# Group 0's tap sums moved to TensorE, x plus beta of the last batch made early, and every engine's queue rewritten

## The chip, the core and the metric

The kernel is one program on one core of a Trainium2 chip. Its time is device microseconds (us) from one launch; the runs shown are three executions, and the profile is one more. Engines in this text: PE (TensorE), DVE (VectorE), ACT (ScalarE), GpSimd (POOL in the rows), SP (SyncE, which issues most DMAs).

## The reference

x has 4 batches of 1024 rows with 256 features (B, T, D = 4, 1024, 256). Everything is fp32 in the reference.

```python
xn = layernorm(x)                                   # no gamma, no beta
# attention part
u = gelu(xn); n = u / |u|                           # rows of unit length
ema_sim = n @ (ema / |ema|)
seq_sim = max over earlier rows s < t of n[t].n[s]  # row 0 takes ema_sim
gate = 1 - alpha + alpha * exp(-tau * (w * seq_sim + (1 - w) * ema_sim))
attn = u * gate
# ffn part, 9 experts, one picked per row
xm = k[0]*xn[t-1] + k[1]*xn[t] + k[2]*xn[t+1]       # per feature: the three taps
h = xm @ W1[p] + b1[p]
e = argmax(tanh(xm @ Wo1 + bo1) @ Wo2 + bo2)
y = h[e] @ W2[e] + b2[e]
ffn = layernorm(xn + y) * gamma + beta
out = x + attn + ffn
```

## The kernel before

Rows lie on partitions in tiles t of 128, eight to a batch n; batch n has two groups of 512 rows, numbered G = 2n and 2n + 1 through the whole kernel (0 to 7). The whole x is in `x_sb`, the result is built up in `out_sb`. Each engine runs a fixed list of steps. The list is written out by hand: `TURNS` gives each instance of a step a turn, and `order` sorts an engine's steps by it. Nothing is reordered at run time, and an instruction that waits holds up all behind it on its engine.

The steps, by what they do. **Rows:** `row_stats`, `variance`, `invert` (rstd as a power on GpSimd), `shift`, then `norm` writes the normalised tile into `xn_st` (DVE in batch 0, ACT later). **Turned rows:** `transpose` on PE, `keep_x` on ACT copies the tile into `xnT` (features on partitions, one column of padding at each end). **Taps:** for each chunk c of 512 columns and 128 features (four to a batch, two to a group), `tap0` on ACT writes k[0] times the columns into `mixt`, and `tap1` and `tap2` on DVE add the other two; `mix_hi` (ACT) and `mix_lo` (GpSimd) split the sum into two fp16 parts in `xmT`. **Similarity:** `gelu`, `square`, `invert_ss`, `unit`, `unit_turn` (PE), `unit_hi`, `unit_lo`, then `sim` (PE) and `sim_max` (DVE) for twelve pieces of a batch's triangle; `familiar`, `exponent` and `gate` give the gate. **Experts:** `router`, `tanh`, `scores`, `argmax` (six DVE instructions), `pick`, `keep_pick`; SP stores the one-hot rows (`share`) and loads them back spread over partitions (`fetch`, `fetch_tail`); `hidden` q = 1 to 4 on PE, `masked` on DVE, `high` (ACT) and `low` (GpSimd) split the result into fp16 parts, `expert` (PE) sums a tile's result over all experts. **End of a row tile:** `residual` (DVE), `z_square`, `z_var`, `z_invert`, `z_shift`, `affine`, `times_gamma`, `plus_beta`; `gated` adds gate times gelu to x, and `final` adds the two. The weights are scaled by their maxima before they are split (`tap_scale`, `w1_max` to `w1_low_b`, `w2_mean` to `w2_low`); simP, hP and shortP are PSUM banks, and four short banks go round among transposes, turns, scores, picks and experts (`SHORT`).

For the last group (G = 7) the end is other than for the rest: DVE multiplies by gamma into `unit_st`, GpSimd's `plus_beta` adds beta not to z but to x, into the free `xn_st`, and `gated` takes that sum in place of x:

```python
if G == LAST_G:
    pool.wait_ge(affine_loaded, 16 * len(affine_loads))
    pool.wait_ge(tx_done, NT * B)
    pool.wait_ge(gelu_done, NT * B)
    nc.gpsimd.tensor_tensor(in_row(xn_st[:, i]), x_sb[:, b, t], bet[:, :], ALU.add).then_inc(beta_in, 1)
```

## Time and profile before

| what | value |
|---|---|
| median of 3 runs | 240.51 us (238.38 to 241.29) |
| the profiled execution | 238.35 us, span 236.6 us |
| mean granted TensorE clock | 0.935 |
| busy: PE, DVE, ACT, GpSimd | 196.4, 193.4, 165.5, 164.0 us |
| share of the chain that ended last: PE, ACT, DVE, GpSimd | 65%, 10%, 10%, 5% |

The span runs from the first to the last instruction; 1.75 us of the profiled execution lie around it. Busy times leave out waits and DMA issues. The granted clock is a share of 2.4 GHz, so 0.5 is 1.2 GHz.

### The profile page before, as it was taken

How to read it: one execution, taken by the hardware profiler on the slowest of the kernel's cores; microseconds unless marked ns; L12 is line 12 of the kernel's file. 1: busy time of each engine (PE TensorE's matmuls, PEld its weight loads, DVE VectorE, ACT ScalarE, POOL GpSimd, SP SyncE). 2: the span in 40 equal slices, each digit the busy share in tenths (PEclk: the TensorE clock that was granted, in tenths of full speed). 3: DMA queues.
4: the chain of work that ended last, by engine and by line, in shares of the span. 5: the costliest groups of instructions: out<-in, count | busy, mean ns of one | idle time of the engine just before them, and what ended most of it. 6: DMA issues, size and time to landing. Idle time of an engine off the chain costs nothing.

```text
span 236.6 us, 4469 instructions
## 1 busy us (share of the span) xinstructions
PE 196.4 (83%) x1375; PEld 126.5 (53%) x1375; DVE 193.4 (82%) x491; ACT 165.5 (70%) x430; POOL 164.0 (69%) x186
## 2 busy tenths in 40 slices
PE   0463499579999999997899999999999999993920
PEld 0241345325668457764365676855684954682720
DVE  2978999978978999887968977888888668687475
ACT  1689669989997999999896657786443656054420
POOL 5390458933862468965777867799694976895975
PEclk9998589859999999999799999999999999999795
DMA  6898000400004000160041010442013320420013
GB/s 199 218 319 270 0 0 6 115 0 1 3 27 91 3 0 3 53 153 4 6 111 44 3 44 10 111 141 70 0 47 84 77 89 17 102 93 1 0 52 125
DMA packets 17905, 15.92 MB, mean 67 GB/s; under 512 B 1983, under 2 KB 17882, under 8 KB 17882
## 3 DMA queue, kind: packets, MB, share of 16 engines
q1 hardware_dynamic: 16548, 14.97, 22.2%
q10 hardware_dynamic: 1334, 0.66, 1.2%
q8 instruction: 11, 0.18, 0.3%
q14 instruction: 12, 0.10, 0.1%
HBM read 11.17 MB, written 4.46 MB: 66 GB/s over the span
## 4 chain that ended last, share of the span: by engine, by line
PE 65%; ACT 10%; DVE 10%; POOL 5%; issue 4%; DMA 3%; SPq 2%; POOLq 0%; ACTq 0%; DVEq 0%
PE simP L1396 19%; PE hP L1417 19%; PE shortP L1461 5%; PE shortP L1462 5%; PE shortP L1460 5%; DMA b2s<-in_L_ffn_b 3%; PE shortP L1436 3%; PE shortP L1370 2%; PE shortP L1359 2%; ACT xnT L830 2%; POOL xn_st L738 1%; PE shortP L1457 1%; ACT junk L823 1%; PE shortP L1381 1%; PE shortP L1458 1%
## 5 line engine op out<-in xcount | busy, mean ns | idle before, releaser
L714 POOL TENSOR_TENSOR hl<-hm,hh 128x512 f16<-128x512 f32 x32 | 40.1, 1262 | 23.3 <-ACT hh L896 23.1
L1396 PE MATMUL simP<-uT 128*128 128x512 f16 (+3 forms) x288 | 54.3, 328 | 0.3 <-DVE smax L1138 0.3
L1417 PE MATMUL hP<-xmT,w1h 128*128 128x512 f16 x160 | 44.2, 401 | 2.4 <-ACT h L880 1.7
L1461 PE MATMUL shortP<-w2h,hl 128*128 128x256 f16 x128 | 35.6, 278 | 0.0
L1460 PE MATMUL shortP<-w2h,hh 128*128 128x256 f16 x128 | 35.6, 278 | 0.0
L1462 PE MATMUL shortP<-w2l,hh 128*128 128x256 f16 x128 | 35.5, 278 | 0.0
L1396 PEld LDWEIGHTS simP<-uT 128*128 128x128 f16 x288 | 25.5, 99 | 17.8 <-issue 0.5
L1138 DVE TENSOR_REDUCE smax<-simP 128x1 f32<-128x512 f32 (+3 forms) x48 | 26.0, 549 | 7.2 <-PE simP L1396 6.8
L896 ACT CAST hh<-hm 128x512 f16<-128x512 f32 x32 | 19.3, 614 | 16.1 <-DVE hm L1208 16.0
L703 POOL TENSOR_TENSOR xmT<-mixt,xmT 128x512 f16<-128x512 f32 x16 | 19.9, 1249 | 13.4 <-ACT xmT L866 13.3
L729 POOL TENSOR_TENSOR z<-z,gam 128x256 f32<-128x256 f32 x28 | 22.3, 805 | 9.9 <-ACT z L914 9.8
L1208 DVE SCALAR_TENSOR_TENSOR hm<-hP,b1n,mask_sb 128x512 f32<-128x512 f32 x32 | 23.5, 743 | 6.3 <-PE hP L1417 6.3
L1417 PEld LDWEIGHTS hP<-xmT,w1h 128*128 128x128 f16 x160 | 15.0, 101 | 20.0 <-issue 3.4
L1417 PE MATMUL hP<-xmT,w1l 128*128 128x512 f16 x80 | 25.2, 398 | 0.0
L906 ACT ACTIVATE wide<-z,zmean 128x256 f32<-128x256 f32 x32 | 16.2, 506 | 12.6 <-DVE z L1224 12.4
L1224 DVE SCALAR_TENSOR_TENSOR z<-x_sb,inv,shortP 128x256 f32<-128x256 f32 x32 | 15.2, 475 | 10.9 <-PE shortP L1462 10.7
L1359 PE MATMUL shortP<-ident,xn_st 128*128 128x128 f32 x64 | 13.5, 326 | 12.4 <-DVE xn_st L1096 7.9
L741 POOL TENSOR_TENSOR z<-z,bet 128x256 f32<-128x256 f32 x28 | 21.9, 789 | 0.3
L914 ACT ACTIVATE z<-z,zb,zr 128x256 f32<-128x256 f32 x28 | 15.3, 591 | 2.4 <-DVE zb L1241 2.3
L1359 PEld LDWEIGHTS shortP<-ident,xn_st 128*128 128x128 f32 x64 | 8.6, 162 | 15.5 <-issue 8.8
L721 POOL TENSOR_TENSOR zr<-zve,mhalf 128x4 f32<-128x4 f32 (+1 forms) x11 | 10.9, 989 | 7.8 <-DVE zve L1233 7.8
L1067 DVE BATCH_NORM_STATS2 stats<-x_sb 128x6 f32<-128x256 f32 x32 | 11.8, 412 | 4.3 <-DMA x_sb<-in_L_attn_x 4.3
(182 smaller groups left out, 471.4 us busy)
## 6 DMA issues: line engine op xcount, KB each, us to landing
mask_sb<-onehots SPq DMA_DIRECT2D x16, 256.0 KB, 3.9
out<-out_sb SPq DMA_DIRECT2D x14, 256.0 KB, 2.2
x_sb<-in_L_attn_x SPq DMA_DIRECT2D x3, 1024.0 KB, 9.2
x_sb<-in_L_attn_x SPq DMA_DIRECT2D x4, 256.0 KB, 4.2
w1s<-in_L_ffn_W ACTq DMA_DIRECT2D x1, 576.0 KB, 7.7
w2s<-in_L_ffn_W SPq DMA_DIRECT2D x1, 512.0 KB
tB<-onehots SPq DMA_DIRECT2D x16, 32.0 KB, 2.7
mask<-onehots SPq DMA_DIRECT2D x8, 64.0 KB, 3.7
```

Source lines behind the costliest of these rows:

```text
L703: nc.gpsimd.tensor_tensor(xmT[:, n % 2, KD + k, cols], mixt[:, c], xmT[:, n % 2, k, cols], ALU.subtract).then_inc(xl_done, 1)
L714: nc.gpsimd.tensor_tensor(hl[:, g, q - 1], hm[:, m % 4], hh[:, g, q - 1], ALU.subtract).then_inc(lo_done, 1)
L729: nc.gpsimd.tensor_tensor(z[:, g, i], z[:, g, i], gam[:, :], ALU.mult).then_inc(w_gamma, 1)
L741: nc.gpsimd.tensor_tensor(z[:, g, i], z[:, g, i], bet[:, :], ALU.add).then_inc(w_affine, 1)
L1138: nc.vector.reduce_max(smax[:, t, lo // 4:lo // 4 + 1], simP[q % 2][:, 0:(hi - lo) * P], AX.X).then_inc(sim_free, 1)
L1208: stt(hm[:, m % 4], hP[H % 2][:, :], b1n[:, q - 1:q], mask_sb[:, g, q - 1], ALU.add, ALU.mult).then_inc(hm_done, 1)
L1359: last = nc.tensor.transpose(rows[:, k], xn_st[:, t % 4, k], ident[:, :])
L1396: last = mm(bank[:, 0:w], u[:, i * KD + k, t * P:(t + 1) * P], u[:, j * KD + k, lo * P:hi * P], start=(n == 0), stop=(n == len(terms) - 1))
L1417: last = mm(hP[H % 2][:, :], (w1h, w1l)[i][:, k, cols], xmT[:, b % 2, j * KD + k, g * GW:(g + 1) * GW], start=(n == 0), stop=(n == len(ter ...
L1460: mm(bank, hh[:, g, j, cols], w2h[:, j], start=False, stop=False)
L1461: mm(bank, hl[:, g, j, cols], w2h[:, j], start=False, stop=False)
L1462: last = mm(bank, hh[:, g, j, cols], w2l[:, j], start=False, stop=(j == NJ - 1))
```

## The change

Three things are done, and the whole table `TURNS` is new.

First, the taps of the first group of batch 0 (chunks 0 and 1, `ON_PE` = 2). GpSimd makes six 128x128 fp32 matrices with the scaled tap weights on the diagonal (`tap_diag`), in the part of `out_sb` that belongs to batch 3. PE sums the three taps of a chunk as three fp32 matmuls of 512 columns into a short bank (`tap_sum`). ACT's `tap0` copies the sum from there into `mixt`; `tap1` and `tap2` do nothing for these chunks.

Second, `join_beta` on GpSimd adds beta to x for all eight tiles of batch 3 (G = 6 and 7), into `w2s` and `w1s` once the weights' parts have been made from them. `gated` takes the sum in place of x for the whole of batch 3, and `plus_beta` does nothing there, so `final` of G = 6 waits for `times_gamma` alone.

Third, the order of the steps on each engine and the order of the DMAs on SP.

```diff
 TURNS = dict(
-    tap_max=(25,),
+    tap_max=(21,),
...
+    tap_diag=(5,),
...
+    tap_sum=(12, 13, 0, 0, 0, 0, 0, 0, 0, 0, 0, 0, 0, 0, 0, 0),
...
+    join_beta=(0, 0, 0, 0, 0, 0, 0, 0, 0, 0, 0, 0, 0, 0, 0, 0, 0, 0, 0, 0, 0, 0, 0, 0, 18, 19, 22, 25, 27, 28, 29,
+        31),
...
+    ON_PE = KD
+
+    def summed_on_pe(n, c):
+        return n == 0 and c < ON_PE
...
+        def with_beta(G, i):
+            loaded = w1s.rearrange("p e k m -> p (e k m)") if G == LAST_G else w2s.rearrange("p j d -> p (j d)")
+            return loaded[:, i * D:(i + 1) * D]
...
+        diag = out_sb[:, B - 1, 0:3].rearrange("p a (k q) -> p a k q", k=KD)
...
             def plus_beta(G, i):
                 b, g = divmod(G, NG)
                 t, Y = g * GT + i, GT * G + i
-                if G == LAST_G:
-                    pool.wait_ge(affine_loaded, 16 * len(affine_loads))
-                    pool.wait_ge(tx_done, NT * B)
-                    pool.wait_ge(gelu_done, NT * B)
-                    nc.gpsimd.tensor_tensor(in_row(xn_st[:, i]), x_sb[:, b, t], bet[:, :], ALU.add).then_inc(beta_in, 1)
-                else:
+                if b < B - 1:
                     pool.wait_ge(w_gamma, Y + 1)
                     nc.gpsimd.tensor_tensor(z[:, g, i], z[:, g, i], bet[:, :], ALU.add).then_inc(w_affine, 1)
+
+            def tap_diag():
+                pool.wait_ge(taps_ready, 1)
+                for tap in range(3):
+                    for k in range(KD):
+                        nc.gpsimd.tensor_scalar(diag[:, tap, k], ident[:, :], kmix_s[:, tap, k:k + 1], None,
+                                                ALU.mult).then_inc(diag_ready, 1)
+
+            def join_beta(G, i):
+                b, g = divmod(G, NG)
+                if b == B - 1:
+                    pool.wait_ge(affine_loaded, 16 * len(affine_loads))
+                    pool.wait_ge(x_loaded[b - 1], 16)
+                    if G == LAST_G:
+                        pool.wait_ge(w1_ready, 2)
+                    else:
+                        pool.wait_ge(w2_ready, 1)
+                    nc.gpsimd.tensor_tensor(with_beta(G, i), x_sb[:, b, g * GT + i], bet[:, :],
+                                            ALU.add).then_inc(beta_in, 1)
...
                 need(act, xl_done, CHUNKS * (n - 1) + c + 1)
+                if summed_on_pe(n, c):
+                    act.wait_ge(conv_ready, c + 1)
+                    nc.scalar.copy(mixt[:, c], short("tap_sum", n, c)[:, :]).then_inc(m0_done, 1)
+                    return
...
             def tap1(n, c):
+                if summed_on_pe(n, c):
+                    return
...
                 rest = x_sb[:, b, t]
-                if G == LAST_G:
-                    dve.wait_ge(beta_in, i + 1)
-                    rest = in_row(xn_st[:, i])
+                if b == B - 1:
+                    dve.wait_ge(beta_in, t + 1)
+                    rest = with_beta(G, i)
...
+            def tap_sum(n, c):
+                if not summed_on_pe(n, c):
+                    return
+                h, k = divmod(c, KD)
+                pe.wait_ge(diag_ready, 3 * KD)
+                pe.wait_ge(xe_done, min(NT, GT * (h + 1) + 1))
+                short_free("tap_sum", n, c)
+                for tap in range(3):
+                    last = mm(short("tap_sum", n, c)[:, :], diag[:, tap, k], xnT[:, k, tap + h * GW:tap + (h + 1) * GW],
+                              start=tap == 0, stop=tap == 2)
+                last.then_inc(conv_ready, 1)
```

**GpSimd, the end of the program.** hl is `low`, zr `z_invert`, the rows with bet are `plus_beta` and those with gam `times_gamma`; `out_sb<-out_sb,z` is `final`. Before:

```order
L729 TENSOR_TENSOR z<-z,gam 128x256
L749 TENSOR_TENSOR out_sb<-out_sb,z 128x256
L741 TENSOR_TENSOR z<-z,bet 128x256 x2
L721 TENSOR_TENSOR zr<-zve,mhalf 128x1
L738 TENSOR_TENSOR xn_st<-x_sb,bet 128x256
L749 TENSOR_TENSOR out_sb<-out_sb,z 128x256
L738 TENSOR_TENSOR xn_st<-x_sb,bet 128x256 x2
L721 TENSOR_TENSOR zr<-zve,mhalf 128x1
L738 TENSOR_TENSOR xn_st<-x_sb,bet 128x256
L721 TENSOR_TENSOR zr<-zve,mhalf 128x1 x2
```

Now:

```order
L728 TENSOR_TENSOR hl<-hm,hh 128x512 x2
L735 TENSOR_TENSOR zr<-zve,mhalf 128x4
L728 TENSOR_TENSOR hl<-hm,hh 128x512 x2
L743 TENSOR_TENSOR z<-z,gam 128x256 x4
L735 TENSOR_TENSOR zr<-zve,mhalf 128x1
L780 TENSOR_TENSOR out_sb<-out_sb,z 128x256
L735 TENSOR_TENSOR zr<-zve,mhalf 128x1
L780 TENSOR_TENSOR out_sb<-out_sb,z 128x256
L735 TENSOR_TENSOR zr<-zve,mhalf 128x1 x2
```

The additions of beta (two to z in the third row of the first piece, four to x) are gone, and the powers follow each other with only the two `final` between them.

**DVE, in the first 35 us, around `w1_low_a`** (the two 128x2x64 rows of w1l). The rows on sc and b1n at the start of the first piece are `more_scale`; those on amax, sc and nmean in the second are `w2_scale`; mixt is a tap. Before:

```order
L1067 BN_STATS stats<-x_sb 128x6
L1017 TENSOR_TENSOR sc<-sc 128x1
L1018 TENSOR_TENSOR sc<-sc 128x1
L1019 RECIPROCAL sc<-sc 128x1
L1020 TENSOR_SCALAR b1n<-cols,sc 128x5
L1119 SCALAR_TENSOR_TENSOR mixt<-xnT,kmix_s,mixt 128x512
L1050 SCALAR_TENSOR_TENSOR w1l<-w1s,sc,w1h 128x2x64
L1051 SCALAR_TENSOR_TENSOR w1l<-w1s,sc,w1h 128x2x64
L1057 SCALAR_TENSOR_TENSOR w1l<-w1s,sc,w1h 128x512 x2
L1036 COPY amax<-simP 128x2
```

Now:

```order
L1081 TENSOR_TENSOR sc<-sc 128x1
L1082 RECIPROCAL sc<-sc 128x1
L1083 TENSOR_TENSOR sc<-sc 128x1
L1085 TENSOR_SCALAR nmean<-nmean,sc 128x5
L1086 TENSOR_SCALAR nmean<-nmean,sc 128x1
L1087 TENSOR_SCALAR sc<-sc 128x1
L1164 SCALAR_TENSOR_TENSOR mixt<-xnT,kmix_s,mixt 128x512
L1144 TENSOR_SCALAR ss_b<-ss 128x4
L1127 SCALAR_TENSOR_TENSOR nbias<-mv,rstd 128x8
L1091 SCALAR_TENSOR_TENSOR w1l<-w1s,sc,w1h 128x2x64
L1092 SCALAR_TENSOR_TENSOR w1l<-w1s,sc,w1h 128x2x64
L1156 SCALAR_TENSOR_TENSOR mixt<-xnT,kmix_s,mixt 128x512
```

`w1_low_a` stood behind `more_scale` and one tap, with `w2_scale` behind `w1_low_b`; now `w2_scale` is ahead of it, with a tap, `bound_ss` and `shift` between.

**ACT, in the same stretch, around `tanh`** (the row sT); h is `keep_h8`, w2s, b2s, w2h and b2h are `w2_high`, uT is `unit_hi`, xmT `mix_hi`. Before:

```order
L848 CAST uT<-shortP 128x2x128
L866 CAST xmT<-mixt 128x512
L880 COPY h<-hP 64x512
L873 ACTIVATE sT<-hP,cols,sc 64x512
L791 ACTIVATE w2s<-w2s,nmean,sc 128x256 x5
L793 ACTIVATE b2s<-b2s,nmean,sc 128x256
L796 CAST w2h<-w2s 128x1280
L797 CAST b2h<-b2s 128x256
```

Now:

```order
L808 ACTIVATE w1h<-w1s,sc 128x512 x2
L823 ACTIVATE w2s<-w2s,nmean,sc 128x256 x5
L825 ACTIVATE b2s<-b2s,nmean,sc 128x256
L828 CAST w2h<-w2s 128x1280
L829 CAST b2h<-b2s 128x256
L907 CAST xmT<-mixt 128x512 x2
L914 ACTIVATE sT<-hP,cols,sc 64x512
L882 CAST uT<-shortP 128x2x128
```

`tanh` of group 0 stood ahead of `w2_high`; now it is behind it and behind two `mix_hi`.

On PE, `tap_sum(0,0)` and `tap_sum(0,1)` stand behind `transpose(0,6)`, and `w2_turn` and `unit_turn(0,0)` behind them; and ahead of `hidden(0,3)` there now stand also `sim(0,6)`, `sim(0,7)`, `transpose(2,0)`, `transpose(2,1)` and `unit_turn(0,7)`, which stood behind it.

## Rows read from the trace of the kernel before

**Rows 1.** Busy time by stretch: stretch, its length, busy us (instructions) by engine, PEclk, DMA share, GB/s.
```profile
0.00:49.56 49.56, 26.48 (x133) 15.81 (x134) 41.23 (x154) 37.22 (x103) 28.88 (x49) 0.86 0.45 134
49.56:107.00 57.44, 56.92 (x432) 37.02 (x429) 50.54 (x123) 54.82 (x154) 35.49 (x31) 0.98 0.13 34
107.00:113.10 6.10, 3.61 (x25) 1.88 (x23) 4.79 (x18) 6.10 (x20) 3.90 (x3) 1.00 0.01 4
113.10:118.00 4.90, 4.88 (x18) 1.82 (x19) 4.87 (x9) 4.19 (x10) 3.75 (x5) 0.65 0.03 7
214.80:218.40 3.60, 0.04 (x1) 0.00 (x1) 3.17 (x6) 0.75 (x2) 2.30 (x2) 1.00 0.00 0
...
21.00:22.00 1.00, 0.00 (x0) 0.00 (x0) 0.41 (x2) 1.00 (x3) 0.00 (x0) 0.83 1.04 330
```

**Rows 2.** DVE in order of time, the end: start, us, instruction, [idle before <-releaser].
```profile
226.41 0.48 DVE L1224 SCALAR_TENSOR_TENSOR z<-x_sb,inv,shortP 128x256 f32<-128x256 f32 x1 [0.61 <-PE shortP L1462]
...
228.94 0.86 DVE L1260 SCALAR_TENSOR_TENSOR out_sb<-out_sb,gate,xn_st 128x256 f32<-128x256 f32 x1 [0.44 <-POOL xn_st L738]
...
233.41 1.00 DVE L1272 SCALAR_TENSOR_TENSOR out_sb<-unit_st,zr,out_sb 128x256 f32<-128x256 f32 x2
```

**Rows 3.** GpSimd in order of time, the end.
```profile
227.85 0.99 POOL L738 TENSOR_TENSOR xn_st<-x_sb,bet 128x256 f32<-128x256 f32 x1
...
231.21 0.74 POOL L721 TENSOR_TENSOR zr<-zve,mhalf 128x1 f32<-128x1 f32 x1
231.92 0.72 POOL L738 TENSOR_TENSOR xn_st<-x_sb,bet 128x256 f32<-128x256 f32 x1
```

**Rows 4.** SP's DMA issues for group 0's picks.
```profile
39.85 0.34 SPq L605 DMA_DIRECT2D onehots<-ohT  x1
41.34 0.80 SPq L622 DMA_DIRECT2D tB<-onehots  x2
```

**Rows 5.** GpSimd groups by line and shape: xcount | busy us, mean ns | idle before.
```profile
L696 POOL TENSOR_SCALAR unit_st<-out_sb,rnorm 128x256 f32<-128x256 f32 x8 | 7.4, 934 | 0.2
L643 POOL TENSOR_SCALAR_AFFINE_SELECT ident<-ident 128x128 f32<-128x128 f32 x1 | 0.3, 292 | 0.2 <-POOL not_first L640 0.2
```

**Rows 6.** The line of tap1: duration ns min/median/max, first and last start.
```profile
L1113 DVE SCALAR_TENSOR_TENSOR mixt<-xnT,kmix_s,mixt x16: 723/746/1650, 20.5 to 135.8; 128x512 f32<-128x512 f32 x16
```

**Rows 7.** PE in order of time, 29 to 51 us.
```profile
29.10 1.89 PE L1417 MATMUL hP<-xmT,w1h 128*128 128x512 f16 x4 [0.61 <-DVE w1l L1051]
...
40.01 1.46 PE L1396 MATMUL simP<-uT 128*128 128x512 f16 x6
41.30 0.82 PE L1359 MATMUL shortP<-ident,xn_st 128*128 128x128 f32 x6
41.96 0.22 PE L1396 MATMUL simP<-uT 128*128 128x128 f16 x1
...
49.43 1.46 PE L1417 MATMUL hP<-xmT,w1h 128*128 128x512 f16 x3
```

**Rows 8.** DVE in order of time, 25 to 48 us.
```profile
25.01 0.16 DVE L1008 COPY amax<-simP 128x3 f32<-128x3 f32 x1
...
28.43 0.34 DVE L1050 SCALAR_TENSOR_TENSOR w1l<-w1s,sc,w1h 128x128 f16<-128x128 f32 x1
...
32.72 0.14 DVE L1046 TENSOR_SCALAR sc<-sc 128x1 f32<-128x1 f32 x1
...
47.96 0.74 DVE L1203 SCALAR_TENSOR_TENSOR hm<-h,b1n,mask 64x512 f32<-64x512 f32 x1 [0.72 <-DMA mask<-onehots]
```

**Rows 9.** ACT in order of time, 13 to 40 us.
```profile
13.78 0.19 ACT L785 ACTIVATION_READ_ACCUMULATOR wide<-b2s 128x1 f32 x1
...
32.48 0.77 ACT L873 ACTIVATE sT<-hP,cols,sc 64x512 f32<-64x512 f32 x1
...
37.54 0.40 ACT L797 CAST b2h<-b2s 128x256 f16<-128x256 f32 x1
...
39.27 0.56 ACT L885 CAST ohT<-shortP 32x512 f16<-32x512 f32 x1
```

More of the change, by code:

```diff
@@ L143 @@
[L143 to L150 removed]
+    w2_max=(29,),
@@ new lines @@
+    w2_turn=(14,),
+    w2_top=(43,),
+    w2_spread=(22,),
+    w2_scale=(46,),
+    w2_high=(38,),
+    w2_low=(16,),
+    ema_norm=(27,),
+    ema_pow=(10,),
+    constants=(83,),
+    tap_diag=(5,),
+    row_stats=(1, 2, 4, 5, 6, 7, 10, 12, 30, 31, 32, 33, 34, 35, 36, 37, 56, 57, 58, 62, 64, 65, 66, 68, 75, 76,
+        78, 81, 84, 89, 90, 92),
+    variance=(3, 8, 15, 0, 0, 41, 0, 0, 70, 0, 0, 95),
+    invert=(1, 2, 3, 0, 0, 12, 0, 0, 24, 0, 0, 32),
+    shift=(9, 13, 20, 0, 0, 49, 0, 0, 91, 0, 0, 123),
@@ L168 @@
     argmax="decisions", hidden="pairs", masked="blocks", high="blocks", low="pairs", expert="rows",
[L169 removed]
+    residual="rows", z_square="rows", affine="rows", times_gamma="rows", plus_beta="rows", join_beta="rows", gated="rows", z_var="rows", z_invert="rows",
     final="rows", store="rows",
```

240 lines of the change are left out of this document (121 added, 119 removed).

## The prediction

> **What bounds the kernel now.** Forecast: 236.0 us. I read the busy shares first (the table above): PE and DVE are busy over 80% of the span, and neither is the bound throughout. The busy time by stretch says where the free time lies [rows 1]: in the first 49.56 us PE is busy for 26.5, then almost without a gap until hidden(7,4) ends at 214.8, except at 107 to 113 (3.6 busy of 6.1), after which it runs at clock 0.65 in the mean for 4.9 us. Behind 214.8 there is no PE-bound work but four expert rows. So three places count: when PE gets into its closed stretch, whether 107 to 113 shrinks, and the end. ACT is busy in 54.8 of 57.4 us of the stretch ahead of 107 [rows 1], so there the pace is as much ACT's as PE's.
>
> The last us belong to GpSimd: the last z is summed by DVE at 226.41, but gated(7,0) waits until 228.94 for x plus beta [rows 2], which GpSimd makes four times in between rstd powers [rows 3]; the last final starts in the pair at 233.41 [rows 2] and ends at 234.4, and the last store ends the span 2.2 later.
>
> **The end, changed.** join_beta makes x plus beta of the whole batch 3 early; plus_beta for b = 3 is gone. That takes eight additions of 128x256 off GpSimd's last 20 us. What is late next is read from DVE's new order behind the last residual (start 226.41, 0.48 long): times_gamma twice, final(7,1), z_var(7,3), final(7,2), times_gamma, final(7,3). At 0.45 to 0.5 each [rows 2] and 0.2 for the variance, z_var starts 1.8 behind the residual's start, the power on GpSimd needs 0.1 and 0.7 (it stands at 231.21, ahead of the last addition [rows 3]) and is back at +2.6; the last final starts then and ends at +3.1. Before it ended at 234.4 - 226.4 = +8.0. **The end gives 4.9 us.** Cover: final(6,3) now stands ahead of the last powers on GpSimd, but its inputs are there before the last residual; if it did stand in the way it would cost one addition, 0.7. Ahead of it, expert(7,0) waits for the last low in an idle of 3.6 us [rows 1]. By the new order I walk that gap to 3.3 with one hidden step more on its near side; I take 0.4 less, bounds -1 to +1.
>
> **The eight additions where they now stand.** GpSimd does them between mix_lo(0,2) and low(0,1). At 0.7 each [rows 3] they are 5.6 us. Walked in order, GpSimd starts low(0,1) no earlier than 53.7, while high(0,1) that feeds it comes at about 58, so they cost nothing if mix_hi(1,0) and norm(2,0), which need mix_lo(1,0) and invert(2,2), come no earlier than I get (about 51). Without that cover up to 3 us. They also stand beside DVE's tap steps, which take 0.72 alone and up to 1.65 [rows 6]. The Trainium skill (SBUF — State Buffer, Who interferes with whom) says that a DVE instruction with two SBUF inputs and a GpSimd instruction that reads SBUF exclude each other, the second waiting out the first. By that rule four taps of batch 1 could be held 0.7 each, and the masks of group 0 would be met up to 1 us later; it speaks against the change, and I keep it in the range.
>
> **The taps of group 0.** Removed: two tap0 on ACT, two tap1 and two tap2 on DVE, 4 x 0.73 = 2.9 us of DVE [rows 6]. Added: six diagonal matrices on GpSimd, six fp32 matmuls of 512 columns, two copies on ACT for the two tap0.
> The diagonals (128x128, scalar per partition) are not in the trace: the same form at 128x256 takes 0.934, an affine select of 128x128 takes 0.292 [rows 5]; I take 0.55, half the data and a fixed part, bounds 0.29 and 0.93. tap_scale moves ahead of ema_norm and the maxima; walking DVE's new order with its old durations gives the scaled taps at 13.1, so all six stand at 16.4 (bounds 14.9 to 18.7).
> The fp32 matmul: a 128x128 fp32 pass takes 0.11 (six start 41.30, the next matmul 41.96) [rows 7], a matmul here is two records, so one of 512 columns is 2 x 4 x 0.11 = 0.88 and six are 5.3; a bound above is the half clock, 10.6, and below one record each, 2.6.
> They start when keep_x(0,4) is through: behind w2_mean, which ends at 13.97 [rows 9], ACT now has three gelu, three squares and five copies, 3.7 to 3.9, so at 17.9, with the diagonals there. tap_sum(0,1) ends at 23.2.
>
> **What waits for them.** PE's unit_turn(0,0) stands behind both; so does unit_hi(0,0) on ACT and, on DVE, unit_lo(0,0), which is ahead of variance(1,2) and w1_scale. DVE gets to unit_lo at about 21.1 and is released at 24.25: the 2.9 us saved turn into a wait. w1_scale starts at 25.35, before 25.01 [rows 8]. Then the new order has w2_top, more_scale, tap1(0,2), all of w2_scale (ten short instructions, 1.6 us; the last of them was the row at 32.72), tap2(0,2) and shift ahead of w1_low_a: 1.3 + 4.1 later it starts at 30.75, before 28.43 [rows 8]. router(0) starts at 31.4 instead of 29.10 [rows 7].
> On ACT w2_high (33.28 to 37.9 [rows 9], 4.6 us) and two mix_hi now stand ahead of tanh(0): released by w2_scale at 29.9, it pushes tanh to 35.9, before 32.48 [rows 9]. argmax(0,*) is spread among row statistics, and keep_pick(0) stands behind 20 steps of batch 1 on ACT, 8.7 us at their usual lengths from 36.9 on: 45.6, before 39.27 [rows 9]. From the share to the first masked step took 39.85 to 47.96, 8.1 us [rows 4, 8]; fetch now goes ahead of fetch_tail, which saves that one's 0.80 [rows 4]. Masks at 53.5, hidden(0,3) at 55.0, before 49.43 [rows 7]: +5.6.
> PE meanwhile has done more: sim(0,6), sim(0,7), transpose(2,0), (2,1) and unit_turn(0,7) now stand ahead of hidden(0,3). Six matmuls of 512 columns take 1.3 [rows 7], sim(0,7) with 256 columns half of that, three pairs of turns 0.22 each: 2.7. **So PE enters its closed stretch with a lag of 2.9 us.** But ACT does not lag: it has 11 us of batch 1 and 2 steps ahead of high(0,0), and its idle time by 50 us comes out the same as before (12 us). Since ACT sets the pace up to 107, the lag is partly met where PE waited anyway: 2.5 us idle at 107 to 113 and 2.0 lost at half clock behind it [rows 1]. I take 2.0 of the 2.9, bounds 0 and 4.5; left +0.9.
>
> **Sum**, on the profiled execution (238.35 us for a span of 236.6): +0.9 - 0.4 - 4.9 = -4.4, that is 233.95, a ratio of 0.9815. The runs' median is 240.51, 0.9% above the profiled one, so as a median 236.0. A time within 2% of 240.51 (235.7 to 245.3) can't be told from no change, and the forecast lies at that border.
>
> **Rivals.**
> A. The middle improves with the new queues: all of the idle and slow clock at 107 to 118 goes (4.5 of 2.9, so -1.6), and the end gives its 4.9 and 1.0: 238.35 - 7.5 = 230.9, median 232.9. For it: ACT has its batch 2 steps earlier, and nothing else holds PE there. Against it: ACT's own work is the same. The lower bound of the tap sums ends here too: at 2.6 instead of 5.3 the head comes 2.7 earlier, the lag is nil, and the median 233. Chance 0.25.
> B. The lag is carried whole: 238.35 + 2.9 - 5.3 = 235.95, median 238.1. For it: from 118 to 214.8 PE is the bound without a gap. Chance 0.22.
> C. Slower: the tap sums run at half clock. Before, the clock fell in the us after 21, in which PE did nothing [rows 1]. If it falls before 18, the six matmuls take 10.6, w1_scale, tanh and the masks come 5.3 later, and with nothing absorbed the time is 238.35 + 2.9 + 5.3 - 4.9 = 241.65, median 243.8. It decides from 2 us of extra delay, since the end gives 4.9 against 2.9. Against it: PE is busy from 15.9 to the sums' start. The Trainium skill (TensorE: Matmul & The Clock Gate, What's actually happening) says the slow clock is the default and activity releases it; by that a dense run of six long matmuls would lift it, and the 10.6 would not be reached. Chance 0.12.
> D. The additions are not hidden at 38 to 54 and come back there, so that the masks' steps and low(0,*) are late by 3: 237, median 239.1. Chance 0.08.
> The forecast itself has 0.33.
>
> **Range and chances.** The likeliest case reaches from 234 to 238; taking in A and B and most of D gives 231.5 to 241.0. Leaving out C and the ends of A leaves 0.8. Below 235.7: A and half of the forecast and a little of B, 0.46. Slower than 245.3: the tail of C, 0.05. The rest 0.49.
>
> **What would show it.** The last residual to the last final in about 3 us and no GpSimd addition with beta behind 200; tap_sum's twelve records in 5.3 us from 18; DVE idle some 3 us ahead of unit_lo(0,0); w1_low_a near 30.8, tanh(0) near 36, hidden(0,3) near 55; ACT closed up to 107. Wrong if tap_sum takes under 3 us (then the whole head is earlier than before), if masks arrive before 50, or if new waits open in 118 to 214, of which the order alone tells nothing.

## The result and the profile after

The changed kernel takes 244.26 us in the median of four executions (242.80 to 244.81), the kernel before 239.58 beside it, of four too: ratio 1.018, interval 1.009 to 1.027. Six more executions gave 243.91, ratio 1.018 (1.010 to 1.025). So it is slower, by 1.8% as measured, and whether by 2% the interval leaves open; the forecast was 236.0, a range of 231.5 to 241.0. The profiled execution took 244.77 us for a span of 243.0 (before 238.35 and 236.6). Executions of the kernel before lie between 236.8 and 243.0 us, and since the ratios leave out the slow ones and the medians keep them, the two can tell a different size: in the job of "w1_low first", "pick first", "beta late" and "awake, w1_low, pick", where most of the eight executions of before were left out, by up to 1.6%.

The end came as forecast. DVE of the changed kernel, the end:

```profile
237.68 0.47 DVE L1269 SCALAR_TENSOR_TENSOR z<-x_sb,inv,shortP 128x256 f32<-128x256 f32 x1
...
239.26 0.20 DVE L1278 TENSOR_SCALAR zve<-zss,sc 128x1 f32<-128x1 f32 x1
239.38 0.47 DVE L1317 SCALAR_TENSOR_TENSOR out_sb<-unit_st,zr,out_sb 128x256 f32<-128x256 f32 x1
239.78 0.47 DVE L1294 SCALAR_TENSOR_TENSOR unit_st<-z,zmean,gam 128x256 f32<-128x256 f32 x1
240.35 0.48 DVE L1317 SCALAR_TENSOR_TENSOR out_sb<-unit_st,zr,out_sb 128x256 f32<-128x256 f32 x1
```

From the last residual's start to the end of the last final it is 3.15 us, before 8.0 [rows 2]; no gate waits for GpSimd. But the last residual starts at 237.68 instead of 226.41 [rows 2]. The loss lies ahead of it. PE in the head, to be held against rows 7:

```profile
16.25 0.59 PE L1383 MATMUL simP<-ident,amax 128*3 128x128 f32 x2 [3.77 <-DVE amax L1037]
16.77 1.54 PE L1409 MATMUL shortP<-ident,xn_st 128*128 128x128 f32 x6
18.11 7.28 PE L1420 MATMUL shortP<-xnT,out_sb 128*128 128x512 f32 x12
...
34.09 1.89 PE L1479 MATMUL hP<-xmT,w1h 128*128 128x512 f16 x4 [4.57 <-DVE w1l L1092]
...
48.88 0.38 PE L1506 MATMUL shortP<-ident,ohp 128*32 128x128 f16 x4 [1.84 <-ACT xnT L864]
...
57.05 2.95 PE L1458 MATMUL simP<-uT 128*128 128x512 f16 x7 [3.76 <-DVE uT L1149]
...
62.26 1.40 PE L1479 MATMUL hP<-xmT,w1h 128*128 128x512 f16 x4
```

The sums take 7.3 us, router(0) starts at 34.09 instead of 29.10, and hidden(0,3), the last row, at 62.26 instead of 49.43 [rows 7]. Two waits are new there: 4.57 us ahead of the router for w1_low (0.61 before, rows 7), 3.76 ahead of sim(0,6) for unit_lo(0,5). DVE beside it (rows 8 of before):

```profile
26.51 0.42 DVE L1149 TENSOR_TENSOR uT<-shortP,uT 128x256 f16<-128x256 f32 x1 [5.20 <-ACT uT L882]
...
29.45 1.65 DVE L1156 SCALAR_TENSOR_TENSOR mixt<-xnT,kmix_s,mixt 128x512 f32<-128x512 f32 x1
...
33.43 0.34 DVE L1091 SCALAR_TENSOR_TENSOR w1l<-w1s,sc,w1h 128x128 f16<-128x128 f32 x1
...
51.61 2.68 DVE L1156 SCALAR_TENSOR_TENSOR mixt<-xnT,kmix_s,mixt 128x512 f32<-128x512 f32 x2 [0.71 <-ACT mixt L896]
...
56.60 0.40 DVE L1149 TENSOR_TENSOR uT<-shortP,uT 128x256 f16<-128x256 f32 x1
...
59.09 0.74 DVE L1248 SCALAR_TENSOR_TENSOR hm<-h,b1n,mask 64x512 f32<-64x512 f32 x1
```

DVE idles 5.2 us for the first unit_lo behind the sums, its taps take 1.65 and 1.34 each instead of 0.72 where GpSimd works beside them (`mix_lo` beside the first, additions of beta beside the pair), and the first masked step (L1248) starts at 59.09, before 47.96 [rows 8]. ACT (rows 9 of before) and GpSimd, the rows that name the steps:

```profile
22.92 0.58 ACT L894 COPY mixt<-shortP 128x512 f32<-128x512 f32 x1 [4.20 <-PE shortP L1420]
...
38.46 0.77 ACT L914 ACTIVATE sT<-hP,cols,sc 64x512 f32<-64x512 f32 x1
...
49.34 0.57 ACT L926 CAST ohT<-shortP 32x512 f16<-32x512 f32 x1
```

```profile
13.23 3.59 POOL L756 TENSOR_SCALAR out_sb<-ident,kmix_s 128x128 f32<-128x128 f32 x6
...
42.74 1.42 POOL L768 TENSOR_TENSOR w2s<-x_sb,bet 128x256 f32<-128x256 f32 x2
...
50.97 2.09 POOL L768 TENSOR_TENSOR w1s<-x_sb,bet 128x256 f32<-128x256 f32 x3
```

**One account for every run.** Busy time and granted clock of the two kernels in three stretches; the columns are stretch, length, busy us (instructions) of PE, PEld, DVE, ACT, GpSimd, then PEclk, DMA share, GB/s. Before:

```profile
0.00:62.00 62.00, 38.71 (x194) 22.10 (x195) 52.28 (x183) 48.45 (x131) 34.75 (x54) 0.86 0.36 108
62.00:200.00 138.00, 134.89 (x1003) 88.39 (x1002) 116.16 (x259) 106.31 (x274) 100.60 (x100) 0.99 0.19 51
```

After:

```profile
0.00:62.00 62.00, 38.28 (x162) 21.13 (x163) 48.32 (x172) 45.66 (x130) 41.24 (x65) 0.87 0.36 108
62.00:200.00 138.00, 134.03 (x985) 87.54 (x984) 117.23 (x251) 104.93 (x264) 93.13 (x91) 0.98 0.18 46
```

Behind 62 us PE is closed in both: 3.1 and 4.0 us idle of 138. So what the span is made of is decided by what PE has done by 62 us. I take, for each microsecond, PE's busy time times its clock (that is, half of it at 0.5), and leave out what the version adds to PE (tap sums, filling products), which is what its whole work at full clock exceeds the 184.6 us of the kernel before by; what lies ahead of a trace's first clock record is taken at half clock, as the records' lengths there show. Before: 62 less 23.3 idle less 8.3 lost to the clock = 30.4 us of its own work at full clock. After: 62 less 23.7 less 11.5 less 4.7 for the sums = 22.1. **PE goes into the closed stretch 8.3 us behind**, with as much idle time as before although 4.7 us of work were added. From 62 to 200 another 1.3 is lost (idle and clock 6.1 instead of 4.8), behind 200 3.1 is won (12.4 instead of 15.5): 8.3 + 1.3 - 3.1 = 6.5, and the spans differ by 6.4.

The same for every kernel run (E is PE's own work done by 62 us, in us at full clock; then come the profiled execution's span and its sum with E; the median is of all executions, n of them):

| run | median (n) | ratio to before | router(0) | keep_pick(0) | first mask | E | span | span + E |
|---|---|---|---|---|---|---|---|---|
| before | 240.4 (100) | 1 | 29.1 | 39.3 | 48.0 | 30.4 | 236.6 | 267.0 |
| changed | 244.26 (4) | 1.018 | 34.1 | 49.3 | 59.1 | 22.1 | 243.0 | 265.1 |
| again | 243.91 (6) | 1.018 | 34.5 | 49.8 | 59.4 | 22.0 | 243.6 | 265.6 |
| beta alone | 237.86 (4) | 0.989 | 29.6 | 39.7 | 48.3 | 29.6 | 233.7 | 263.3 |
| beta alone, late | 237.00 (6) | 0.990 | 29.6 | 41.1 | 49.9 | 27.5 | 235.8 | 263.3 |
| + PE filled | 237.52 (12) | 0.990 | 29.3 | 40.8 | 48.6 | 27.7 | 236.0 | 263.7 |
| + w1 early | 238.49 (12) | 0.998 | 28.5 | 40.9 | 50.6 | 26.6 | 236.6 | 263.2 |
| old order + sums | 242.55 (10) | 1.007 | 33.9 | 45.3 | 55.1 | 22.0 | 240.2 | 262.2 |
| the same, filled, late | 239.71 (12) | 1.001 | 33.4 | 44.8 | 53.0 | 24.6 | 238.1 | 262.7 |
| new order, no sums | 243.07 (10) | 1.015 | 32.3 | 47.5 | 57.2 | 23.4 | 241.6 | 265.0 |
| changed, PE awake | 243.17 (10) | 1.005 | 32.4 | 47.9 | 57.5 | 22.3 | 241.4 | 263.7 |
| changed, w1_low first | 247.69 (4) | 1.040 | 30.6 | 53.1 | 61.9 | 20.9 | 245.5 | 266.4 |
| + tanh first | 244.20 (4) | 1.019 | 30.8 | 50.2 | 59.3 | 21.6 | 242.2 | 263.8 |
| changed, pick first | 241.88 (4) | 1.018 | 32.8 | 42.7 | 54.6 | 24.1 | 240.5 | 264.6 |
| changed, beta late | 240.87 (4) | 1.015 | 33.1 | 47.8 | 56.0 | 25.7 | 237.6 | 263.3 |
| awake, w1_low, pick | 245.78 (4) | 1.032 | 28.9 | 46.2 | 58.0 | 21.6 | 245.7 | 267.3 |
| awake, pick, beta late | 242.23 (6) | 1.010 | 32.3 | 43.3 | 54.5 | 25.2 | 238.3 | 263.5 |
| all mended | 243.62 (6) | 1.013 | 28.6 | 43.9 | 55.4 | 24.4 | 244.0 | 268.4 |
| old head, new rest | 240.93 (12) | 1.005 | 29.4 | 41.0 | 49.6 | 24.0 | 239.1 | 263.1 |
| new head, old rest | 242.29 (12) | 1.011 | 32.7 | 46.9 | 54.3 | 23.4 | 240.4 | 263.8 |

In 16 of the 19 runs with the early beta the span plus E is 262.2 to 265.6; "w1_low first", "awake, w1_low, pick" and "all mended" lie above, at 266.4 to 268.4, and the profiled executions of the last two were 1.7 and 2.2 us above the median of their run. The kernel before, with its longer end, has 267.0. Where router(0), the picked rows or the first mask stand says less: "all mended" has them 4 to 6 us earlier than the changed kernel and no better time.

### The profile page after: what moved, and what is told of

It is laid out like the page before. It is cut to its first block, busy times and chain, and to the rows that moved or that the text cites. A ratio compares the mean times of both kernels' runs of the same rounds, so it can differ in the third digit from the quotient of the medians.

```text
span 243.0 us, 4505 instructions
## 1 busy us (share of the span) xinstructions
PE 205.3 (84%) x1387; PEld 130.5 (54%) x1387; DVE 197.4 (81%) x487; ACT 166.6 (69%) x430; POOL 166.0 (68%) x192
## 3 DMA queue, kind: packets, MB, share of 16 engines
q1 hardware_dynamic: 16548, 14.97, 21.6%
## 4 chain that ended last, share of the span: by engine, by line
PE 61%; DVE 11%; ACT 11%; issue 9%; DMA 3%; SPq 2%; POOL 0%; DVEq 0%; ACTq 0%
PE hP L1479 19%; PE simP L1458 15%; PE shortP L1522 5%; PE shortP L1524 5%; PE shortP L1523 5%; PE shortP L1420 3%; ACT xn_st L838 3%; DMA ema_row<-in_L_attn_ema_out 3%; PE shortP L1498 2%; PE shortP L1432 2%; ACT junk L855 2%; DVE mixt L1156 2%; PE shortP L1519 1%; PE shortP L1409 1%; ACT out_sb L847 1%
## 5 line engine op out<-in xcount | busy, mean ns | idle before, releaser
L1458 PE MATMUL simP<-uT 128*128 128x512 f16 (+3 forms) x288 | 56.3, 334 | 5.3 <-DVE uT L1149 3.8
L728 POOL TENSOR_TENSOR hl<-hm,hh 128x512 f16<-128x512 f32 x32 | 39.5, 1236 | 21.5 <-ACT hh L937 21.5
L1479 PE MATMUL hP<-xmT,w1h 128*128 128x512 f16 x160 | 45.3, 409 | 6.7 <-DVE w1l L1092 4.6
L1458 PEld LDWEIGHTS simP<-uT 128*128 128x128 f16 x288 | 25.6, 100 | 24.1 <-DVE uT L1149 4.3
L947 ACT ACTIVATE wide<-z,zmean 128x256 f32<-128x256 f32 x32 | 16.2, 506 | 24.4 <-DVE z L1269 24.2
L1479 PEld LDWEIGHTS hP<-xmT,w1h 128*128 128x128 f16 x160 | 15.6, 103 | 24.7 <-DVE w1l L1092 4.7
L1253 DVE SCALAR_TENSOR_TENSOR hm<-hP,b1n,mask_sb 128x512 f32<-128x512 f32 x32 | 23.7, 744 | 5.0 <-PE hP L1479 4.8
L743 POOL TENSOR_TENSOR z<-z,gam 128x256 f32<-128x256 f32 x28 | 21.5, 781 | 6.7 <-ACT z L955 6.7
L1479 PE MATMUL hP<-xmT,w1l 128*128 128x512 f16 x80 | 25.6, 404 | 0.0
L750 POOL TENSOR_TENSOR z<-z,bet 128x256 f32<-128x256 f32 x24 | 19.4, 814 | 0.2
L1149 DVE TENSOR_TENSOR uT<-shortP,uT 128x256 f16<-128x256 f32 x32 | 13.1, 416 | 6.9 <-ACT uT L882 6.6
L735 POOL TENSOR_TENSOR zr<-zve,mhalf 128x4 f32<-128x4 f32 (+1 forms) x11 | 9.8, 891 | 12.9 <-DVE zve L1278 12.7
L955 ACT ACTIVATE z<-z,zb,zr 128x256 f32<-128x256 f32 x28 | 15.5, 593 | 1.7 <-DVE zb L1286 1.6
L838 ACT ACTIVATE xn_st<-x_sb,nbias,rstd 128x256 f32<-128x256 f32 x24 | 14.2, 621 | 3.3 <-issue 3.2
```

The source lines that it names most:

```text
L728: nc.gpsimd.tensor_tensor(hl[:, g, q - 1], hm[:, m % 4], hh[:, g, q - 1], ALU.subtract).then_inc(lo_done, 1)
L743: nc.gpsimd.tensor_tensor(z[:, g, i], z[:, g, i], gam[:, :], ALU.mult).then_inc(w_gamma, 1)
L838: nc.scalar.activation(xn_st[:, t % 4], parted(x_sb[:, n, t]), ACT.Identity, bias=nbias[:, n, t:t + 1], scale=rstd[:, n, t:t + 1]).then_in ...
L1253: stt(hm[:, m % 4], hP[H % 2][:, :], b1n[:, q - 1:q], mask_sb[:, g, q - 1], ALU.add, ALU.mult).then_inc(hm_done, 1)
L1458: last = mm(bank[:, 0:w], u[:, i * KD + k, t * P:(t + 1) * P], u[:, j * KD + k, lo * P:hi * P], start=(n == 0), stop=(n == len(terms) - 1))
L1479: last = mm(hP[H % 2][:, :], (w1h, w1l)[i][:, k, cols], xmT[:, b % 2, j * KD + k, g * GW:(g + 1) * GW], start=(n == 0), stop=(n == len(ter ...
```

## The experiments

Kernels that stood together in a job shared the executions of the kernel before. All have the early x plus beta.

**Beta alone.** Edit: the tables of the kernel before, and

```diff
 GpSimd, unit(0,7)
+join_beta(6,0..3)
 low(0,1)
+join_beta(7,0), (7,1)
 exponent(0)
+join_beta(7,2), (7,3)
-plus_beta(6,0..3), (7,0..3)
 behind z_shift(6) on DVE, times_gamma(6,2) on GpSimd: the changed kernel's order
```

> The kernel before with the early x plus beta alone: its own order of steps, the first group's taps on DVE and ACT as before, the eight additions on GpSimd at 48, 53 and 74 us in its idle gaps, and behind the z_shift of group 6 the order of DVE and GpSimd of the changed kernel. Theory Q (the changed kernel loses only in its head, from the new order and the sums; the end is worth what it saved there): the end from the last residual goes from 8.0 to about 3.1 us and the head stays, so 239.6 - 4.9 = 234.7 us. Rival (the additions cost by contention or the GpSimd queue, and the end saves less because the last gate is reached as late as before): 237 to 239 us, with the first hidden pairs (hidden(0,3), 49.4 us before) over 1 us later.

Measured: 237.86, 0.989 (0.983 to 0.995). The end is 3.1 us, the last residual 228.5 instead of 226.4: 2.7 us of the 4.9 arrive in the median. The forecast of 234.7 missed by 3.2, and the rival's range of 237 to 239 holds, though hidden(0,3) came at 50.15, 0.7 later than before, where it had asked for over 1. So the end's saving is real and part of it is given back ahead; whether by the additions or by the spread of single executions is not settled by this run.

**Old order with the sums.** Edit: that kernel and

```diff
+ON_PE = KD
 GpSimd: unit(0,3)
+tap_diag
 PE: w1_spread, unit_turn(0,3)
+tap_sum(0,0), tap_sum(0,1)
 ACT: the two copies and their mix_hi behind w1_high_b
 DVE: w1_top, w1_scale, unit_lo(0,0), (0,1), row_stats(1,6), (1,7), more_scale and w1_low behind row_stats(1,5)
```

> The same as the run with the early x plus beta alone, and the three-tap sums of group 0 on PE besides, in the order of the kernel before: the diagonals behind the fourth unit vector on GpSimd (18 to 21.5 us), the sums behind w1_spread and unit_turn(0,3) on PE, at the full clock. Theory Q (the order costs, not the sums): twelve records of 0.43 us, 5.1 us in a stretch where PE had 5.9 us of idle time, router(0) at 28 to 30 us and hidden(0,3) at 49 to 51 us, total within 1.5 us of the run without them. Theory S (the sums themselves cost the head, wherever they stand): router(0) at 33 us or later and the total 3 us or more above the run without them.

Measured: 242.55, 4.7 above the run before it, router(0) at 33.91. PE:

```profile
23.08 0.66 PE L1432 MATMUL shortP<-ident,unit_st 128*128 128x128 f32 x2 [1.43 <-DVE uT L1149]
23.53 7.73 PE L1420 MATMUL shortP<-xnT,out_sb 128*128 128x512 f32 x12
```

The first of them ran at half clock here too (7.73 us for the twelve), behind a wait of 1.43 us and another of 1.54, and everything behind them moved. Theory S (the sums cost wherever they stand) holds for the two places tried; Q as I had put it (the order alone) falls. The run also moves steps of DVE and ACT to suit the sums, so the 4.7 us are the price of both.

**New order without the sums.** Edit: ON_PE = 0, no tap_diag and tap_sum; tap1 and tap2 of chunks 0 and 1 on DVE at row_stats(1,4) to (1,7), where it idled; the rest untouched.

> The changed kernel with the taps of group 0 back on DVE and ACT (no diagonals, no sums on PE), in its own order of steps otherwise; tap1 and tap2 of chunks 0 and 1 stand on DVE among the row statistics of batch 1, where it sat idle. Theory Q (the order costs): unit_lo(0,0) comes 2 to 3 us earlier than its 26.5 us, but w2_high stays ahead of tanh and the batch 1 steps ahead of keep_pick(0), so hidden(0,3) comes at 59 to 61 us instead of 62.3 and the total is 241 to 244 us. Theory S (the sums cost): hidden(0,3) at 53 us or earlier and the total at 236 us or under.

Measured: 243.07, hidden(0,3) at 60.3, 2.0 ahead of the changed kernel, and the total within 1.2 us of it. So the order costs 5.2 us over beta alone by itself, and sums and order together 6.0 to 6.4, not 9.9: the sums stand in idle time that the new order has anyway (by 62 us PE idles 27.3 us here and 23.7 with them).

**PE awake.** Edit:

```diff
 def w1_turn():
+    for _ in range(8):
+        mm(hP[0][:, 0:P], ident[:, :], ident[:, :], start=True, stop=True)
     pe.wait_ge(w1_amax, 1)
```

> The changed kernel with eight fp32 products of the identity with itself put on PE ahead of w1_turn, in its idle stretch of 12.5 to 16.3 us, into a bank that nothing uses yet. Theory C (PE rose late in its clock because it sat idle there): the first records of the tap sums take 0.43 us instead of 0.85, the sums end near 22.7 instead of 25.3 us, unit_lo(0,0) comes at about 24 instead of 26.5 us, and the total falls by 1 to 3 us to 241.5 to 243.5. Rival D (the records were slow because the loads ran until 22.5 us at 350 GB/s): they stay at 0.85 us until 22 us and the total stays at 244.

PE of this run, the fillers and the sums:

```profile
13.04 3.78 PE L1382 MATMUL hP<-ident 128*128 128x128 f32 x16
16.75 0.59 PE L1385 MATMUL simP<-ident,amax 128*3 128x128 f32 x2
17.27 0.92 PE L1411 MATMUL shortP<-ident,xn_st 128*128 128x128 f32 x6
18.26 5.39 PE L1422 MATMUL shortP<-xnT,out_sb 128*128 128x512 f32 x12
```

5.39 instead of 7.28 with the same loads running beside: theory C is shown, D falls. unit_lo(0,0) comes at 24.8. The total is 243.17, 0.7 to 1.1 lower by the medians (the ratios, 1.005 against 1.018, would make it more): the slow clock is a real part, and by the medians a small one.

**Pieces of the old order put back.** First w1_low:

```diff
 DVE: more_scale
+w1_low_a, w1_low_b
 tap1(0,2), w2_scale, tap2(0,2), bound_ss(0,1), shift(1,2)
-w1_low_a
 tap1(0,3)
-w1_low_b
 ACT: w1_high_b directly behind w1_high_a
```

> The changed kernel with one piece of the old order back: w1_low_a and w1_low_b stand on DVE directly behind more_scale, ahead of tap1(0,2) and w2_scale, and w1_high_b directly behind w1_high_a on ACT. Theory Q (the lag of the head is the sum of several steps that now stand too late, and goes to the end nearly whole): router(0) starts at about 30.5 instead of 34.1 us, but tanh still stands behind w2_high and keep_pick(0) behind the steps of batch 1, so of these 3.5 us only 1 to 2 reach hidden(0,3) (62.3 us) and the end: 242 to 243.5 us. Rival R (the router's start is the whole lag): hidden(0,3) at 58.5 and the total 241 us.

Measured: 247.69, 3.4 us slower, with router(0) at 30.6 as said. ACT shows why:

```profile
34.56 2.56 ACT L823 ACTIVATE w2s<-w2s,nmean,sc 128x256 f32<-128x256 f32 x5 [3.14 <-DVE sc L1087]
...
40.28 0.77 ACT L914 ACTIVATE sT<-hP,cols,sc 64x512 f32<-64x512 f32 x1
```

w2_high now waits 3.14 us for w2_scale, and tanh stands behind w2_high. Both expectations missed the sign. The counter-run puts tanh first:

```diff
 ACT: tap0(0,3)
+keep_h8(0), tanh(0)
 w2_high, mix_hi(0,2), mix_hi(0,3)
-tanh(0)
```

> The changed kernel with w1_low_a and w1_low_b directly behind more_scale, as in the run that came out at 247.7 us, and keep_h8(0) and tanh(0) ahead of w2_high besides. Theory T: router(0) at 30.6 us as there, but tanh at 33.5 to 35 instead of 40.3, keep_pick(0) at 46 to 49 instead of 53.1, and the total 241 to 243.5. Rival (the w1 parts' place on DVE itself costs, by what they hold up there): the total stays above 245.

```profile
32.91 0.77 ACT L914 ACTIVATE sT<-hP,cols,sc 64x512 f32<-64x512 f32 x1
34.72 2.57 ACT L823 ACTIVATE w2s<-w2s,nmean,sc 128x256 f32<-128x256 f32 x5 [1.04 <-DVE sc L1087]
```

tanh at 32.91, total 244.20: the 3.5 us are back, so tanh behind w2_high was what the first piece lost by, as theory T says. Its figures missed, though: keep_pick(0) is at 50.2 instead of 46 to 49, the total 0.7 above its range, and the changed kernel is not beaten.

Then the picked rows:

```diff
+PE: pick(0) behind transpose(1,1)
+ACT: keep_h8(0), keep_pick(0) behind square(1,1)
+DVE: argmax(0,0..5) from behind row_stats(2,3) on, unit_lo(0,4) and row_stats(2,4) between; unit_lo(0,5), masked(0,0..2) behind tap2(1,1)
```

> The changed kernel with another piece of the old order: the six argmax steps of group 0 on DVE directly behind the scores, pick(0) on PE behind transpose(1,1), keep_h8(0) and keep_pick(0) on ACT behind square(1,1), and unit_lo(0,5) and the first three masked steps on DVE behind tap2(1,1). Theory Q: keep_pick(0) at 43.5 to 45 instead of 49.3 us, the masks at 50 to 51 us, hidden(0,3) at 56 to 58 instead of 62.3, and the total 3 to 5 us lower, 239.5 to 241.5. Rival B2 (the steps of batch 1 and 2 that stood ahead are needed as early as the picked rows): hidden(0,3) earlier but the total within 1.5 us of 244.

Measured: 241.88; keep_pick(0) at 42.7, earlier by 6.6, the first mask at 54.6, hidden(0,3) at 59.9: by the medians 2.0 to 2.4 lower (the ratio is the changed kernel's, 1.018). Q had asked for 3 to 5, masks at 50 to 51 and hidden(0,3) at 56 to 58: of the 6.6 us only 4.5 reached the mask and 2.4 reached hidden(0,3).

Then the additions:

```diff
 GpSimd: low(0,4)
+join_beta(6,0)
 exponent(0)
+join_beta(6,1..3)
 low(1,1) +join_beta(7,0), low(1,2) +join_beta(7,1), exponent(1) +join_beta(7,2), (7,3)
```

> The changed kernel with the eight early additions of beta moved on GpSimd from 43 to 58 us behind low(0,4), exponent(0), low(1,1), low(1,2) and exponent(1), so that none runs beside tap1 of batch 1 and ahead of w2_high's users. Theory K (contention of the additions with DVE costs part of the head): tap1(1,0) and tap1(1,1) take 1.4 us together instead of 2.7, unit_lo(0,5) comes 1.5 to 2.5 us earlier than 56.6, the total falls by 1 to 2.5 us. Rival: DVE was not what PE waited for beyond this wait, and the total stays within 0.7 us of 244.

DVE of this run:

```profile
50.10 1.63 DVE L1156 SCALAR_TENSOR_TENSOR mixt<-xnT,kmix_s,mixt 128x512 f32<-128x512 f32 x2 [1.99 <-ACT mixt L896]
...
54.03 0.41 DVE L1149 TENSOR_TENSOR uT<-shortP,uT 128x256 f16<-128x256 f32 x1
```

The pair of taps takes 1.63 instead of 2.68, unit_lo(0,5) comes 2.6 us earlier (1.0 of it, as unit_lo(0,0) shows, the execution was ahead from the start), and the median is 240.87, 3.0 to 3.4 below the changed kernel: more than theory K asked, and by the medians the most that any one piece gives. The ratios, 1.015 (1.009 to 1.021) and 1.018, do not tell the two kernels apart, so the wait is shown and the size is not.

**Pieces together.** w1_low and the picked rows, PE awake:

```diff
+the edits of "w1_low first", "pick first" and "PE awake"
```

> Both pieces of the old order, and the eight products that keep PE awake ahead of w1_turn. Theory Q with C: router(0) at 29 to 30 us, keep_pick(0) at 40 to 42, hidden(0,3) at 51 to 54, and the total at 234 to 237 us, below the kernel before. Rival (the lag of the head is not what the end shows; something else in the middle of the new order costs): the head comes back as said and the total stays above 239.

245.78, where theory Q had 234 to 237 and keep_pick(0) at 40 to 42 (it came at 46.2). w1_low ahead of w2_scale again put tanh late (38.6; 36.7 with PE awake alone), so I read this as the loss of the first piece once more. Awake, picked rows, additions late:

```diff
+the edits of "PE awake", "pick first" and "beta late"
```

> The changed kernel with the three things that helped one by one together: PE kept awake ahead of w1_turn, the picked rows of group 0 early, the additions of beta late. If their gains add (1.1, 2.4 and 3.4 us of 244.3): 237 to 238 us. If they are the same microseconds counted three times: 240 to 241 us.

242.23, three executions at 240.1 to 240.6 and three at 243.8 to 244.8, where gains that add had 237 to 238: they do not add. All of it, tanh first too:

```diff
+the edits of the run before, "w1_low first" and "tanh first"
```

> The changed kernel with everything of the head's order mended together: the additions late, the picked rows early, PE awake ahead of w1_turn, w1_low_a and w1_low_b directly behind more_scale, and now keep_h8(0) and tanh(0) ahead of w2_high on ACT. Theory T (w1_low ahead of w2_scale is worth something only where tanh no longer stands behind w2_high; that is why the same move alone made it slower): router(0) at 29 to 30 us, tanh at 32 to 34, keep_pick(0) by 40 to 42, and the total at 237 to 239. Rival M (what is left of the lag lies in the order behind 50 us): the head as said and the total at 240 or more.

243.62, with router(0) at 28.6, tanh at 30.7 and keep_pick(0) at 43.9, the last 1.7 earlier than the forecast had it for the changed kernel. The first mask came 11.5 us behind keep_pick(0) (8.7 before), and E is 24.4. The total is rival M's; the head is better than theory T's up to tanh, and keep_pick(0) is later than the 40 to 42 that both had. The profile shows what moving keep_pick(0) up did. ACT, PE and DVE of it:

```profile
43.89 0.57 ACT L926 CAST ohT<-shortP 32x512 f16<-32x512 f32 x1 [2.87 <-PE shortP L1508]
...
46.46 2.54 PE L1460 MATMUL simP<-uT 128*128 128x512 f16 x6
...
49.03 0.69 DVE L1183 TENSOR_REDUCE smax<-simP 128x1 f32<-128x512 f32 x1 [4.36 <-PE simP L1460]
...
55.36 0.73 DVE L1248 SCALAR_TENSOR_TENSOR hm<-h,b1n,mask 64x512 f32<-64x512 f32 x1
```

ACT stands 2.87 us at keep_pick(0) with the rows of batch 1 behind it; PE waits for these (1.18 and 0.74 us) ahead of its sim pieces, DVE 4.36 us for such a piece, and from 49.03 on DVE works through to the mask without a gap. So the mask is held by DVE's queue, and as I read it the fault of the new order (a step that waits ahead of ready ones) has only moved to ACT. The changed kernel once more, with no edit, beside "all mended" and "tanh first" (243.91, ratio 1.018):

> The changed kernel itself once more, as the base of the three beside it: 244 to 245 us by what was measured, 1.4 to 1.8% above the kernel before.

**The two orders spliced at 50 us**, no sums, beta late, each beside "beta alone, late" (237.0):

```diff
-one order throughout
+old head: PE to transpose(1,7), DVE to masked(0,2), ACT to high(0,1), GpSimd to unit(0,7); behind: new order
```

> No sums on PE, additions late. On each engine the steps up to about 50 us in the order of the kernel before (PE to transpose(1,7), DVE to masked(0,2), ACT to high(0,1), GpSimd to unit(0,7)), all that follows in the order of the changed kernel. Theory H (the new order loses its time ahead of 50 us; behind it it is as good as the old one): within 1 us of the same kernel with the old order throughout, 237.0, so 236.5 to 238.5. Theory M (it loses behind 50 us): 240 to 243.

```diff
+new head: PE to pick(0), DVE to row_stats(3,4), ACT to keep_pick(0), GpSimd to unit(0,7); behind: old order
```

> The other half: no sums, additions late, on each engine the steps up to about 50 us in the order of the changed kernel (PE to pick(0), DVE to row_stats(3,4), ACT to keep_pick(0), GpSimd to unit(0,7)), all that follows in the order of the kernel before. Theory H: 240 to 243. Theory M: 236.5 to 238.5, with keep_pick(0) at 47 to 48 us and what is behind it caught up.

240.93 and 242.29: each half alone costs, 3.9 and 5.3. The two do not add up either: the whole new order without sums stands at 243.07. What the new order does behind 50 us is seen on PE of the first of the two, and not in its twin. Old head, new rest:

```profile
55.68 2.95 PE L1456 MATMUL simP<-uT 128*128 128x512 f16 x7 [4.36 <-DVE uT L1147]
```

Old order throughout:

```profile
50.74 0.69 PE L1407 MATMUL shortP<-ident,xn_st 128*128 128x128 f32 x2 [2.38 <-ACT xn_st L838]
51.32 1.89 PE L1477 MATMUL hP<-xmT,w1h 128*128 128x512 f16 x4
53.00 1.06 PE L1477 MATMUL hP<-xmT,w1l 128*128 128x512 f16 x2
```

With hidden(0,3), whose inputs are there, next on PE it works from 50.74 on; with sim(0,6) next it sits 4.36 us until unit_lo(0,5), which DVE reaches behind four taps and two row statistics, and then works at half clock. The idle time by 62 us is 29.7 against 25.6: the 4.1 between them is of the size of this wait, and the medians differ by 3.9. All that stands behind 50 us differs between the two runs, so the wait is seen and its price is read off; no run moves sim(0,6) and its followers alone. The changed kernel has the same wait (3.76, above).

**Towards a better kernel**, all in the old order:

```diff
 "beta alone", GpSimd:
-join_beta behind unit(0,7), low(0,1), exponent(0)
+join_beta behind low(0,4), exponent(0), low(1,1), low(1,2), exponent(1)
```

> The run with the early x plus beta alone, with the eight additions moved later on GpSimd: behind low(0,4), exponent(0), low(1,1), low(1,2) and exponent(1) instead of behind unit(0,7), low(0,1) and exponent(0). Theory K (the additions cost where DVE is on the way to PE's next work, in the head, and little elsewhere): the last residual comes 1 to 2 us earlier than in that run and the total falls from 237.9 to 236 to 237. Rival (they cost about the same at any place): 237.5 to 238.5.

237.00 (0.983 to 0.997), 0.9 below "beta alone", within what four and six executions can tell. The place of the additions matters little here, where it mattered most in the new order.

```diff
 DVE
+w1_top ahead of row_stats(1,3), w1_scale behind tap1(0,1)
+more_scale, unit_lo(0,0), w1_low_a behind tap2(0,1)
 ACT: +w1_high_a ahead of mix_hi(0,0)    PE: +w1_spread ahead of w2_spread
```

> The run before this one with w1's scale made earlier in the old head: w1_top on DVE ahead of row_stats(1,3) (19 instead of 23.8 us), w1_scale behind tap1(0,1), w1_high_a on ACT ahead of mix_hi(0,0), w1_low_a ahead of tap2(0,2), and w1_spread ahead of w2_spread on PE. Theory Q (each microsecond by which router(0) and what hangs on it come earlier goes to the end): router(0) at 27.5 to 28.5 instead of 29.5 us, hidden(0,3) 1 us earlier, the total 0.7 to 1.2 us lower than the run before this one. Rival: tanh is followed by w2_high and the wait moves there, no change.

238.49: router(0) 1.0 earlier as said, the total 1.5 later. Its taps on DVE moved back by w1_scale, PE idled 5.95 us ahead of unit_turn(0,3), and the first mask came 0.8 later. A miss.

```diff
 "old order with the sums", additions late, and on PE
+4 products of ident with itself ahead of w2_spread, 1 ahead of w1_spread
+tap_sum(0,0), tap_sum(0,1) directly behind w1_spread
```

> The sums in the order of the kernel before, with the additions late, the sums directly behind w1_spread, and five products of the identity with itself ahead of w2_spread and w1_spread, so that PE stays awake at 19 to 21.5 us. Theory P (PE's own work is what the span is made of, so records added to it cost their time where they push router(0), at whatever clock): the records take 0.43 us, router(0) comes at 30 to 31 instead of 33.9 us, and the total is 238 to 240, 1.5 to 2.5 above the same order without sums. Rival (only the half clock made them dear): the total equals that of the same order without sums, 236 to 237.

```profile
23.64 7.09 PE L1424 MATMUL shortP<-xnT,out_sb 128*128 128x512 f32 x12 [1.43 <-DVE uT L1149]
```

239.71, as theory P had it by the total (2.7 over the order without sums), but the five products did not bridge the wait for unit_lo(0,0) and the sums took 7.09; so the cost at full clock in this place was not tried.

```diff
 def w1_spread():
+    12 products of ident with itself into hP[0]
     ...
+    8 products
```

> The order of the kernel before with the early x plus beta alone and late on GpSimd, and on PE twelve products of the identity with itself ahead of w1_spread and eight behind it, which fill its idle time of 21 to 27 us. Theory C (an idle PE falls to the lower clock and its next work pays): router(0) and hidden(0,1) take half their time (2.1 instead of 4.2 us), tanh at 31 instead of 32.9, and the total falls by 1 to 2 us to 235 to 236. Rival (the time goes into the next wait for ACT and DVE): within 0.5 us of 237.0.

```profile
20.80 2.94 PE L1385 MATMUL hP<-ident 128*128 128x128 f32 x24
...
29.28 1.04 PE L1481 MATMUL hP<-xmT,w1h 128*128 128x512 f16 x4 [1.21 <-DVE w1l L1090]
```

The router's four records take 1.04 instead of 1.89 [rows 7], tanh is 1.5 earlier, and the median is 237.52 beside 237.00: the time went into the next waits, the rival. The best versions are the three with beta alone, 0.989 and twice 0.990 of the kernel before (each interval below 1, and within 2% of it), and the products gained nothing there.

## Why the prediction was wrong, step by step

- **The end, 4.9 us**: right in its place (3.15 us behind the last residual, forecast 3.1). With beta alone the median gained 2.7 to 2.9.
- **The gap ahead of expert(7,0), -0.4**: wrong. The gap grew, from 3.58 us to the 4.47 below, and behind it PE ran at half clock for 4.9 us (3.4 before); idle and clock behind 200 gave 3.1 in all where the steps had 5.3.

```profile
228.81 0.37 PE L1519 MATMUL shortP<-w2h,tA 128*128 128x256 f16 x1 [4.47 <-issue]
```

```profile
229.00:232.00 3.00, 3.00 (x16) 2.07 (x15) 1.34 (x4) 1.73 (x4) 2.67 (x4) 0.50 0.00 0
```

- **The diagonals**: right. Six in 3.59 us, 0.6 each (forecast 0.55), from 13.23 (13.1).
- **The sums, 5.3 us from 17.9**: start right (18.11), length 7.3. The first records follow each other in 0.85 us, the last in 0.43; the forecast's 0.44 a record holds at full clock. Rival C named the mechanism and gave it 5.3 more instead of 2.0; its argument against, that PE is busy from 15.9 on, held from 16.25 only and did not help: PE had idled 3.77 us until then, and its records were still at half clock at 18.1. The Trainium skill (TensorE: Matmul & The Clock Gate, What's actually happening) was read rightly there: the slow clock is where PE starts from, and the dense run of matmuls lifted it. The trace agrees: the records take 0.85 us from 18.1 and 0.43 from 22.2, within the sums. That the loads running beside them were not the cause is shown by "PE awake".
- **What waits for them** failed by growing at each step: unit_lo(0,0) 2.3 later than forecast, w1_low 2.7, router 2.7, tanh 2.6, keep_pick(0) 3.7, the first mask 5.6, hidden(0,3) 7.3. 2.0 is the clock (1.7 came back with PE awake), 0.9 the tap at 29.45 that took 1.65. Behind 40 us I read it as DVE beside the additions (the run with them late takes back 3.1 at the mask, 1.0 of it from the start), and PE's wait for unit_lo(0,5).
- **The eight additions cost nothing**: wrong by the DVE rows, and by the medians the dearest single piece, 3.0 to 3.4 us (under 1 in the old order). I asked only whether they hold up GpSimd, and kept the rule on contention in the range (up to 1 us); they hold up DVE, on whose unit_lo(0,5) PE waits. The rule of the Trainium skill (SBUF — State Buffer, Who interferes with whom) was the one to believe; the trace agrees: taps of 1.65 and 1.34 beside GpSimd, 0.72 alone.
- **PE enters with a lag of 2.9, of which the middle absorbs 2.0**: this is the step that failed. The lag is 8.3 us of work, and from 62 to 200 nothing was absorbed (1.3 was added). The gap that was to absorb it came back, 11 us later: 107 to 113 had PE idle for 2.5 us [rows 1], now it idles for 2.3 from 118 to 124.4 and runs at half clock behind it again (the rows below; the clock's part, taken as 2.0, is 1.7 by rows 1). I had counted 2.7 us of sim and transpose steps ahead of hidden(0,3) as work gained; that they also stand ahead of a hidden step that was ready, and wait themselves, I did not see. Rival B (the lag carried whole) was right as to what becomes of a lag, but took the same 2.9 for its size.

```profile
118.00:124.40 6.40, 4.10 (x27) 1.94 (x24) 5.70 (x16) 6.40 (x20) 3.93 (x3) 1.00 0.00 1
124.40:128.00 3.60, 3.44 (x9) 1.29 (x10) 3.29 (x7) 3.60 (x8) 2.81 (x3) 0.53 0.10 26
```

What stays open: why no mending of the new head brings E above 25.7, and how much of the 8.3 us each of the two named waits is worth by itself.

## What to carry to other kernels

Find the point from which the bound engine is closed, and count how much of its own work at full clock is done by then; here that one number gives the span to 2 us in 16 of 19 versions, while the start of any single step does not. Idle time of an engine is no place for new work unless what stands behind it in its queue is later anyway. A new order of steps is a change of its own, to be costed and run without the rest: for each engine look at whether the next step in its queue waits while a ready one stands behind it, and put nothing of another engine's bulk work beside the steps on which that wait hangs.

## What the runs showed of the hardware

- In the changed kernel the view by windows says clock 1.00 for 18 to 22 us as for 22 to 25.4, though records of the same shape take 0.85 and 0.43 us: the first clock record of this trace lies at 22.0, and what is ahead of it is no measurement. In E that time is counted at half clock.

```profile
18.11 3.62 PE L1420 MATMUL shortP<-xnT,out_sb 128*128 128x512 f32 x4
...
22.21 3.17 PE L1420 MATMUL shortP<-xnT,out_sb 128*128 128x512 f32 x7
```

- The Trainium skill (TensorE: Matmul & The Clock Gate, "Wait — 56ns, not 53.3ns?") gives 427 ns start to start for 512 columns at the slow clock and 216 at the fast. An fp32 record here takes twice that, 0.85 and 0.43, and an fp32 matmul is two records.
- Short DVE instructions suffer beside GpSimd as well: zmean (128x8) takes 0.82 and 0.88 us in two of the runs beside a GpSimd instruction, and 0.22 without.
